# A transformer layer on one core: the first batch's routing put inside the last eight attention heads

## The chip, the cores and the metric

The kernel runs on one core of a Trainium2 chip, all of it in float32 or float32r except small bfloat16 counting matrices. The metric is the device time of one execution in microseconds. Engines are named as the profile names them: PE is TensorE, DVE VectorE, ACT ScalarE, POOL GpSimd, SP SyncE.

## The reference

Two batches of 2048 tokens, 256 wide. First attention (16 heads of 16, with a decay over distance and keys and values rebuilt from a latent), then a feed-forward part with two shared experts and sixteen routed ones, of which each token takes two.

```python
x = x + _layernorm(attn(_layernorm(x)))
x = x + _layernorm(ffn(_layernorm(x)))
# attn
scores = jnp.einsum('bhqd,bhkd->bhqk', qh, k_rec) / math.sqrt(d)
decay = jnp.exp(-LAMBDA_DECAY * jnp.abs(t[:, None] - t[None, :]))
attn = jax.nn.softmax(scores * decay[None, None, :, :], axis=-1)
out = jnp.einsum('bhqk,bhkd->bhqd', attn, v_rec)   # ... @ W_o
# ffn
out = jnp.einsum('tnm,nmd->td', jax.nn.silu(gs) * us, wd_s)      # shared
probs = jax.nn.softmax(flat @ router_w, axis=-1)
weights, indices = jax.lax.top_k(probs, TOP_K)                  # normalised to 1
h = jax.nn.silu(g) * u * comb[:, :, None]                        # routed
out = out + jnp.einsum('tem,emd->td', h, wd_r)
```

## The kernel before

Three parts follow each other: a prologue (norm, weights, values, keys and queries), 32 heads (n = 0 to 31, the first batch is n = 0 to 15), and a second part that routes and computes the feed-forward layer. Between the heads and the second part all engines meet at a barrier.

**A head** has 16 steps s, each of 128 keys. PE makes the scores of a step in two halves of four PSUM banks' ring (`scores`, L771), DVE multiplies the diagonal chunk with a mask (L660), ACT takes the exponentials (L855), and PE forms the products with the values two steps later (`products`, L787) into one of two accumulator banks (6 and 7, by turns). In eight of 16 steps one chunk of 512 queries is so far away that 0.5 (1 + t)^2 + 0.5 stands for its exponential: DVE reads it (`read_far`, L668), POOL squares and scales it (`far_probs`, L626, L628), and ACT then works on half the width there. The last head alone has no such far chunks. Heads n < 24 come in pairs whose first also projects the keys and queries of a later head (`project`, L746; `prepare` on DVE). After each head DVE copies the accumulator out (L694) and SP stores it.

**A block** is 512 tokens, r = 0 to 7, four to a batch. Its steps, named by the letters that the order list uses: T1 scales the attention's sums (DVE, L1812), Y projects them with W_o (PE, L1852), S1, N1 norm them and add x (DVE, POOL's power L1920), S2, N2 norm again (DVE, POOL, ACT L1905), T2 transposes (PE, L1856), LG makes the router's logits (PE, L1861), EX and TP pick the top two, RK counts ranks (PE), PL and CA place them, SC scatters the rows to DRAM (POOL, indirect DMA, L2269, two calls for each of four tiles). Then U, H, D, Z are the shared experts (PE L2398, L2401, L2416; ACT's SiLU L2318; DVE L2497), and TB and FR build tables over all tokens of a batch. `("P", b, i)` is the routed experts' pipeline: SP fetches pair i + 4 of row tiles (L2217) and PE turns pair i + 1 (L2428) and multiplies (L2446, L2464). `LA` and `LX` are SP's loads for a block. The list `ORDER` names these steps, and each engine walks it in order, taking those that concern it; nothing else orders the second part.

Before, block 0 alone is partly inside the last head (n = 31, `end`): Y in steps 10 and 11, statistics in 12 to 14, T2 in step 15, LG behind the head. Blocks 1 to 4 are routed behind the heads, between the shared experts of blocks 0 to 3. `set_flag` and `partition_all_reduce` (POOL, L646) test whether inputs stay in bounds.

## Time and profile before

| what | value |
|---|---|
| median of 3 runs | 1372.25 us (1370.71 to 1381.06) |
| the profiled execution | 1368.08 us, of which its span is 1364.5 us |
| PE, DVE, ACT, POOL busy | 91%, 53%, 76%, 47% |
| mean granted clock | 0.96 |

The span is the time from the first to the last instruction of the profiled execution. Busy shares are averages over parts that differ: the heads end near 1001 us, and the windows below show each stretch by itself.

### The profile page before, as it was taken

Reading aid. Unit: us, or ns where it says so; the run is one execution under the profiler, and the core shown is the slowest. Engines: PE = TensorE matmul, PEld = TensorE weight load, DVE = VectorE, ACT = ScalarE, POOL = GpSimd, SP = SyncE. Lnnn points to the kernel's source line nnn. Section 1 sums busy time; section 2 is a strip of 40 time slices with the busy share of each in tenths; the row PEclk is TensorE's granted clock in tenths of the full one; section 3 lists DMA queues with packets and bytes.
Section 4 is the critical chain, followed back from the end, with each engine's and each line's share of the span. In section 5 each row is a group of like instructions: output and inputs, shape, how many; then the busy total and the mean of one; then the engine's idle time right before and its main releaser. Section 6 shows DMA issues by size and latency. Waiting matters only on the chain. (4 is left out here: it accounts for less than half of the span.)

```text
span 1364.5 us, 23703 instructions
## 1 busy us (share of the span) xinstructions
PE 1238.6 (91%) x7920; PEld 501.3 (37%) x7921; DVE 722.8 (53%) x1924; ACT 1040.4 (76%) x1403; POOL 640.0 (47%) x745
## 2 busy tenths in 40 slices
PE   7989999999999999999999999999969576789881
PEld 4722222222222222222222222222336365657540
DVE  5644545455454554545545444444344766676664
ACT  4579898998989989899898999999834333544532
POOL 3535454544545445445455544555015543325574
PEclk9989999999999999999999999999979887899986
DMA  8876677557766657666565855665753335558833
GB/s 209 292 185 152 165 165 226 129 150 224 168 164 135 163 133 179 165 152 163 133 161 152 177 110 120 148 137 119 166 142 116 109 120 178 166 179 247 256 120 98
DMA packets 123468, 220.79 MB, mean 162 GB/s; under 512 B 35216, under 2 KB 76816, under 8 KB 115088
## 3 DMA queue, kind: packets, MB, share of 16 engines
q1 hardware_dynamic: 115920, 201.19, 58.1%
q0 software_dynamic: 6144, 16.79, 3.8%
q10 hardware_dynamic: 1280, 1.25, 0.4%
q8 instruction: 67, 1.10, 0.4%
q14 instruction: 57, 0.47, 0.1%
HBM read 151.78 MB, written 71.57 MB: 164 GB/s over the span
## 5 line engine op out<-in xcount | busy, mean ns | idle before, releaser
L855 ACT ACTIVATE work<-ps 128x1024 f32<-128x1024 f32 (+1 forms) x1024 | 854.3, 936 | 66.9 <-PE ps L771 36.4
L787 PE MATMUL ps<-work 128*32 128x512 f32 x4096 | 547.4, 607 | 1.0
L626 POOL TENSOR_TENSOR work<-work 128x512 f32<-128x512 f32 x248 | 258.2, 1041 | 362.9 <-DVE work L668 361.4
L771 PE MATMUL ps<-Q_st,K_st 64*128 64x512 f32 x2048 | 386.8, 452 | 8.8 <-POOLq L616 5.3
L771 PEld LDWEIGHTS ps<-Q_st,K_st 64*128 64x128 f32 x2048 | 168.7, 185 | 450.4 <-ACT work L855 399.9
L660 DVE TENSOR_TENSOR ps<-ps,small 128x256 f32<-128x256 f32 (+1 forms) x512 | 184.5, 360 | 270.3 <-PE ps L771 270.1
L668 DVE TENSOR_SCALAR work<-ps 128x512 f32<-128x512 f32 x248 | 171.1, 690 | 206.5 <-PE ps L771 206.5
L628 POOL TENSOR_SCALAR work<-work 128x512 f32<-128x512 f32 x248 | 163.5, 659 | 21.7
L787 PEld LDWEIGHTS ps<-work 128*32 128x32 f32 x4096 | 81.8, 108 | 169.9 <-issue 169.9
L2287 POOL DMA_INDIRECT xT<-y_dram,decay x64 | 66.6, 1040 | 59.1 <-DMA xT<-y_dram,decay 29.8
L2269 POOL DMA_INDIRECT xs_dram<-part,decay x64 | 70.2, 1097 | 48.6 <-DMA xs_dram<-part,decay 20.3
L2446 PE MATMUL ps<-stack,work 128*128 x384 | 54.0, 286 | 0.2 <-DVE work L2509 0.2
L2446 PEld LDWEIGHTS ps<-stack,work 128*128 128x128 f32 x384 | 49.7, 202 | 0.9 <-issue 0.9
L2428 PE MATMUL ps<-ident,work 128*128 128x128 f32 x192 | 32.2, 292 | 18.1 <-DMA work<-xs_dram 11.5
L746 PE MATMUL ps<-xT,w_unit 128*128 128x512 f32 x96 | 47.6, 618 | 0.0
L2504 DVE COPY work<-ps 128x512 f32<-128x512 f32 x48 | 33.0, 687 | 26.9 <-PE ps L2428 26.0
L2416 PE MATMUL ps<-decay,work 128*128 128x256 f32 x128 | 35.0, 428 | 12.9 <-DVE work L2497 12.9
L2331 ACT ACTIVATE decay<-ps 128x128 f32<-128x128 f32 x48 | 13.2, 275 | 40.7 <-PE ps L2446 40.5
L611 POOL COPY work<-V_all 128x256 f32<-128x256 f32 x31 | 12.4, 399 | 62.3 <-PE ps L787 61.3
L2353 ACT ACTIVATE work<-work,small 128x256 f32<-128x256 f32 x32 | 16.9, 590 | 32.1 <-POOL small L2295 31.9
L1920 POOL TENSOR_TENSOR small<-small 128x4 f32<-128x4 f32 x8 | 8.9, 1113 | 67.3 <-DVE small L1950 67.3
L2464 PE MATMUL ps<-stack,work 64*128 x96 | 35.4, 451 | 5.0 <-ACT work L2345 4.6
(183 smaller groups left out, 1091.8 us busy)
## 6 DMA issues: line engine op xcount, KB each, us to landing
K_st<-halves_dram SPq DMA_DIRECT2D x248, 256.0 KB, 6.0
Q_st<-halves_dram SPq DMA_DIRECT2D x248, 128.0 KB, 6.2
halves_dram<-work SPq DMA_DIRECT2D x56, 512.0 KB, 3.9
work<-xs_dram SPq DMA_DIRECT2D x96, 128.0 KB, 2.6
y_dram<-work SPq DMA_DIRECT2D x48, 256.0 KB, 2.7
work<-in_L_attn_x SPq DMA_DIRECT2D x16, 512.0 KB, 5.2
sums_dram<-work SPq DMA_DIRECT2D x32, 256.0 KB, 7.7
halves_dram<-K_st SPq DMA_DIRECT2D x8, 512.0 KB, 4.4
```

The source lines that it names most:

```text
L626: nc.gpsimd.tensor_tensor(p, p, p, ALU.mult).then_inc(s_["far_sq"], 1)
L628: nc.gpsimd.tensor_scalar(p, p, 0.5, 0.5, ALU.mult, ALU.add).then_inc(s_["far_sb"], 1)
L660: nc.vector.tensor_tensor(own, own, mended, ALU.mult).then_inc(s_["masked"], 1)
L668: nc.vector.tensor_scalar(probs[:, probs_of(turn, s), chunk(c)], ps[:, half_of(turn, s, 0) + c % 2], SCALE, 1.0, ALU.mult, ALU.add).then_i ...
L746: m = nc.tensor.matmul(ps[:, bank], w_unit[:, which, k], xT[:, k, at:at + CH] if isinstance(at, int) else xT[:, k, bass.ds(at, CH)], start ...
L771: m = nc.tensor.matmul(ps[:, half_of(turn, s, k) + c % 2], K_st[tile, par, a, kt * P:(kt + 1) * P], Q_st[tile, par, a, half * CH:(half + 1 ...
L787: m = nc.tensor.matmul(ps[STRIP * c:STRIP * (c + 1), ACC + par], Vg[:, par, kt], probs[:, probs_of(turn, s), chunk(c)], start=s == 0, stop ...
L855: nc.scalar.activation(probs[:, probs_of(turn, s), chunks[0] * CH:(chunks[-1] + 1) * CH], src, ACT.Exp, scale=SCALE).then_inc(s_["exp_done ...
L2269: nc.gpsimd.indirect_dma_start(xs_dram[r // 4], bass.IndirectOffsetOnAxis(ap=at, axis=0), xn[r % 2][:, j], None).then_inc(put_done[r % 2][ ...
L2287: nc.gpsimd.indirect_dma_start(yg[n % 2][:, j, i], None, y_dram[b], bass.IndirectOffsetOnAxis(ap=at, axis=0)).then_inc(fetched(n, j, i), 16)
L2446: m = nc.tensor.matmul(ps[:, GU[g % 2], at:at + P], xsT[:, g % 2, k, a], w_gu[:, k * NE * P:(k + 1) * NE * P][:, bass.ds(experts[i][a], P) ...
L2464: nc.tensor.matmul(ps[:, DOWN[0], 0:D], hT[0:MR, g % 2], w_dr[0:MR, bass.ds(experts[i][0] * 2, D)], start=True, stop=True)
```

## The change

With `ROUTED_AT` = 24, the pairs of heads (24, 25), (26, 27), (28, 29), (30, 31) each carry one block r = 0 to 3 of the first batch. In the first head of a pair stand RK of the block before (step 3), Y (steps 5 and 7), first statistics, norm and sum (8 to 14) and POOL's first power; in the second the second statistics (0 to 3), POOL's factors and the second norm (steps 5 and 7, now on POOL), T2 (9 and 11), LG (12), the exponentials and the picks (13 to 15). Weights and ranks of block r - 1 and the eight scatter calls of block r - 1 are spread over the next pair. What ACT copied out of PSUM there DVE now does (`take`). The last head gets its far chunks on DVE and POOL. POOL's reduction moves from the last head into head 26, step 10. The loads go out on SP from head 23 on. Block 3's ranks and scatter, and blocks 4 and on, stay behind the heads, where the list's beginning is new and `LA` of the next block stands behind `Y` everywhere.

```diff
+                    if n == ROUTED_AT - 1:
                         wait(sp, "rd_out", 16 * H)
                         wait(sp, "w", NPAIR - PPU)
                         wait(sp, "proj_ps", PREPS)
                         wait(sp, "prep_sb", PREPS)
-                        first_block["sync"](sp)
+                        first_block["router_constants"](sp)
+                        first_block["load_sums"](sp, 0)
+                        first_block["load_x"](sp, 0)
...
+                    if n == ROUTED_AT + 2:
+                        first_block["shared_constants"](sp)
+                    if n > ROUTED_AT and par:
+                        if not end:
+                            first_block["load_sums"](sp, (n - ROUTED_AT + 1) // 2)
+                        first_block["load_x"](sp, (n - ROUTED_AT + 1) // 2)
...
+                    r = (n - ROUTED_AT) // 2
+                    for s in range(NSTEP):
+                        if s == 2 and par == 0 and prep:
+                            wait(pool, "proj_ps", 2 * it)
+                            weights((it // PPU + 1) % KD)
+                        if n == ROUTED_AT + 2 and s == 10:
+                            wait(pool, "prep_sb", PREPS)
+                            nc.gpsimd.tensor_tensor(after_bd, bound[:, 0:1], bound[:, 1:2], ALU.mult)
+                            nc.gpsimd.partition_all_reduce(bound_all, bound, P, bass.bass_isa.ReduceOp.max).then_inc(bd_all, 1)
+                        if r >= 0 and par == 0 and s == 11:
+                            first_block["first_factors"](pool, r)
+                        if r >= 0 and par == 1 and s == 5:
+                            first_block["second_factors"](pool, r)
+                        if r >= 0 and par == 1 and s == 7:
+                            first_block["second_norm"](pool, r)
+                        far_probs(turn, n, s, order)
+                        call = {7: 0, 9: 1, 11: 2, 13: 3, 15: 4}.get(s) if par == 0 else {1: 5, 3: 6, 9: 7}.get(s)
+                        if r >= 1 and call is not None:
+                            first_block["scatter"](pool, r - 1, call // 2, call % 2)
...
+            def routing_ahead(r, par, s):
+
+                f = first_block
+                if r >= 1 and par == 0 and s == 4:
+                    f["ranks"](dve, r - 1)
+                if r >= 0 and par == 0 and s in (6, 8):
+                    f["take"](dve, r, f["Y"] + (s - 6) // 2)
+                if r >= 0 and par == 1 and s in (10, 12):
+                    f["take"](dve, r, f["T2"] + (s - 10) // 2)
+                if r >= 0 and par == 1 and s == 13:
+                    f["logits"](dve, r)
+
+            def routing_behind(r, par, s):
+
+                f = first_block
+                if par == 0:
+                    if r >= 1 and s == 0:
+                        f["top_weights_1"](dve, r - 1)
+                    if r >= 1 and s == 1:
+                        f["top_weights_2"](dve, r - 1)
+                    if r >= 1 and s == 3:
+                        f["carry_on"](dve, r - 1)
+                    if r == 0 and s == 4:
+                        f["router_constants_in"](dve)
+                    if s == 4:
+                        f["scale"](dve, r)
+                    if r >= 1 and s == 6:
+                        f["rows"](dve, r - 1)
+                    if s == 8:
+                        f["sums_1"](dve, 0, r, (0, 1))
+                    if s == 10:
+                        f["sums_1"](dve, 0, r, (2, 3))
+                        f["moments_1"](dve, r)
+                    if s == 12:
+                        f["first_norm"](dve, r, (0, 1, 2))
+                    if s == 13:
+                        f["first_norm"](dve, r, (3,))
+                    if s == 14:
+                        f["first_sum"](dve, r)
+                else:
+                    if s == 0:
+                        f["sums_1"](dve, 1, r, (0, 1))
+                    if s == 1:
+                        f["sums_1"](dve, 1, r, (2, 3))
+                    if s == 3:
+                        f["moments_2"](dve, r)
+                    if s == 14:
+                        f["top_picks_1"](dve, r)
+                    if s == 15:
+                        f["top_picks_2"](dve, r)
...
+                if s == 0 and n > ROUTED_AT:
+                    r, odd = divmod(n - 1 - ROUTED_AT, 2)
+                    first_block["drained"](pe, r, first_block["LG"] if odd else first_block["Y"] + 1)
...
+                        r = (n - ROUTED_AT) // 2
+                        if r >= 0 and s == 3:
+                            wait(pe, "o_sb", n)
+                        if r == 0 and par == 0 and s == 5:
+                            first_block["router_constants_in"](pe)
+                        if r >= 1 and par == 0 and s == 3:
+                            first_block["router"](pe, r - 1, first_block["RK"])
+                        if r >= 0 and par == 0 and s in (5, 7):
+                            first_block["router"](pe, r, first_block["Y"] + (s - 5) // 2)
+                        if r >= 0 and par == 1 and s in (9, 11):
+                            first_block["router"](pe, r, first_block["T2"] + (s - 9) // 2)
+                        if r >= 0 and par == 1 and s == 12:
+                            first_block["router"](pe, r, first_block["LG"])
...
-                            chunks = [c for c in (2 * half, 2 * half + 1) if (last and par) or c != FAR_CHUNK.get(kt)]
+                            chunks = [c for c in (2 * half, 2 * half + 1) if c != FAR_CHUNK.get(kt)]
...
+                        if n > ROUTED_AT and par and s == 12:
+                            first_block["exps"](act, (n - ROUTED_AT) // 2)
...
+    if by_rows:
+        ORDER = [("DN", 0), ("TP", 3, 1), ("U", 0, 0), ("RK", 3), ("PL", 3), ("TB", 0, 0), ("TB", 0, 1), ("SC", 3, 0), ("TB", 0, 2), ("TB", 0, 3), ("H", 0, 0), ("U", 0, 1),
...
-    ORDER = ([("DN", 0)] if by_rows else []) + [step for part_ in ORDER for step in ([part_, ("RD", 0)] if part_ == ("CA", 0) and by_rows else [part_])]
+    if by_rows:
+        kept = [step for step in ORDER if step[0] != "LA" or step[1] == 4]
+        ORDER = [later for step in kept for later in ([step, ("LA", step[1] + 1)] if step[0] == "Y" else [step])]
     uses = {"T1": () if by_rows else (T1, T1 + 1), "Y": (Y, Y + 1), "T2": (T2, T2 + 1), "LG": (LG,), "RK": (RK,)}
-    ROUTED_FIRST = range(Y if by_rows else T1, RK)
-    sequence = [(0, u) for u in ROUTED_FIRST]
+    if by_rows:
+        ROUTED_FIRST = [(r - 1 if u == RK else r, u) for r in range(QC) for u in (RK, Y, Y + 1, T2, T2 + 1, LG) if r or u != RK]
+    else:
+        ROUTED_FIRST = [(0, u) for u in range(RK)]
+    sequence = list(ROUTED_FIRST)
...
+            return R if ROUTED_FIRST[i][1] in (T2, T2 + 1, LG) or not by_rows else R + 1
...
+    def take(dve, r, use):
+
+        i = turn[(r, use)]
+        dve.wait_ge(r_ps, i + 1)
+        bank = ps[:, bank_of(i)]
+        if use < T2:
+            h = 2 * (use - Y)
+            e = nc.vector.tensor_copy(y[:, h:h + 2], bank.rearrange("p (j d) -> p j d", j=2))
+        else:
+            e = nc.vector.tensor_copy(xT[:, use - T2, chunk_at(r)], bank)
+        e.then_inc(r_cp, 1)
...
+    def second_norm_pool(pool, r):
+
+        if r >= 2:
+            for i in range(2):
+                pool.wait_ge(put_done[r % 2][i], 16 * CT * (r // 2))
+        for j in range(CT):
+            i_ = nc.gpsimd.tensor_scalar(xn[r % 2][:, j], x1_of(r)[:, j], rstd[1][:, j:j + 1], shift2[:, j:j + 1], ALU.mult, ALU.add)
+        i_.then_inc(xn_sb, 1)
...
+    def few_calls(pool, done, t, i):
+        if t >= 0:
+            n = t // CT
+            pool.wait_ge(done[n % 2][i], 16 * (CT * (n // 2) + t % CT + 1))
+
+    def scatter_call(pool, r, j, i):
+        if j == 0 and i == 0:
+            pool.wait_ge(zero_in, 16 * B)
+            pool.wait_ge(put_sb, r + 1)
+            pool.wait_ge(xn_sb, r + 1)
+        few_calls(pool, put_done, r * CT + j - 1, i)
+        at = put_at[:, r * CT + j, i:i + 1]
+        nc.gpsimd.indirect_dma_start(xs_dram[r // 4], bass.IndirectOffsetOnAxis(ap=at, axis=0), xn[r % 2][:, j], None).then_inc(put_done[r % 2][i], 16)
...
```

PE, steps with block work in them: the rows are scores of a step (Q_st, K_st), products (32x512), and W_o's projection Y (w_qk,work). Before, in the last head:

```order
L771 MATMUL ps<-Q_st,K_st 128x512 x4
L787 MATMUL ps<-work 32x512 x4
L1852 MATMUL ps<-w_qk,work 128x256 x4
L771 MATMUL ps<-Q_st,K_st 128x512 x4
L787 MATMUL ps<-work 32x512 x4
L1852 MATMUL ps<-w_qk,work 128x256 x4
L771 MATMUL ps<-Q_st,K_st 128x512 x4
```

After, in head 26, steps 3 to 8 (the `decay` products are block 0's RK):

```order
L1941 MATMUL ps<-decay 128x32
L1941 MATMUL ps<-decay 128x16
L832 MATMUL ps<-Q_st,K_st 128x512 x4
L851 MATMUL ps<-work 32x512 x4
L832 MATMUL ps<-Q_st,K_st 128x512 x4
L851 MATMUL ps<-work 32x512 x4
L1924 MATMUL ps<-w_qk,work 128x256 x4
L832 MATMUL ps<-Q_st,K_st 128x512 x4
L851 MATMUL ps<-work 32x512 x4
L832 MATMUL ps<-Q_st,K_st 128x512 x4
L851 MATMUL ps<-work 32x512 x4
```

Y has moved from the last head into the first head of each pair, with RK of the block before ahead of it.

POOL around its reduction (L646, now L653): far operations are L626 and L628 (now L633, L635), L1920 (now L2030) is the first power. Before, at the end of head 30 and in head 31:

```order
L626 TENSOR_TENSOR work<-work 128x512
L628 TENSOR_SCALAR work<-work 128x512
L645 TENSOR_TENSOR small<-small 128x1
L646 ISA
L646 ISA small<-small 128x2
L1920 ISA
L1920 TENSOR_TENSOR small<-small 128x4
L1925 TENSOR_TENSOR small<-small 128x4
L1927 TENSOR_TENSOR small<-small 128x4
```

After, in head 26, with scatter calls (L2021):

```order
L2021 DMA xs_dram<-part,decay 32768x256
L633 TENSOR_TENSOR work<-work 128x512
L635 TENSOR_SCALAR work<-work 128x512
L2021 DMA xs_dram<-part,decay 32768x256
L652 TENSOR_TENSOR small<-small 128x1
L653 ISA
L653 ISA small<-small 128x2
L2030 ISA
L2030 TENSOR_TENSOR small<-small 128x4
L633 TENSOR_TENSOR work<-work 128x512
L635 TENSOR_SCALAR work<-work 128x512
L2021 DMA xs_dram<-part,decay 32768x256
```

The reduction and the power, behind which nothing of the heads was queued, now have far operations behind them.

PE, beginning of the second part: up products of the shared experts (xT,w_qk and xT,w_unit), down products (decay,work), and projections of later blocks (w_qk,work). Before:

```order
L1852 MATMUL ps<-w_qk,work 128x256 x8
L1865 MATMUL ps<-decay 128x64
L1869 MATMUL ps<-decay 128x48
L1869 MATMUL ps<-decay 128x32
L1869 MATMUL ps<-decay 128x16
L2398 MATMUL ps<-xT,w_qk 128x512 x2
L2401 MATMUL ps<-xT,w_unit 128x512 x2
L2398 MATMUL ps<-xT,w_qk 128x512 x2
L2401 MATMUL ps<-xT,w_unit 128x512 x2
L2416 MATMUL ps<-decay,work 128x256 x4
L1852 MATMUL ps<-w_qk,work 128x256 x8
```

After:

```order
L2568 MATMUL ps<-xT,w_qk 128x512 x2
L2571 MATMUL ps<-xT,w_unit 128x512 x2
L1937 MATMUL ps<-decay 128x64
L1939 MATMUL ps<-decay 128x64
L1941 MATMUL ps<-decay 128x48
L1941 MATMUL ps<-decay 128x32
L1941 MATMUL ps<-decay 128x16
L1945 MATMUL ps<-decay 128x16
L1947 MATMUL ps<-decay 128x16 x4
L2568 MATMUL ps<-xT,w_qk 128x512 x2
L2571 MATMUL ps<-xT,w_unit 128x512 x2
L2586 MATMUL ps<-decay,work 128x256 x8
```

The projection of block 1 is gone, and shared experts stand back to back.

SP, where the routed pipeline begins: L1806 and L1808 (now L1878 and L1880) are `LA` of block 7, L2217 (now L2396) are fetches of row tiles.

```order
L2217 ISA
L2217 DMA work<-xs_dram 128x256
L2217 ISA
L2217 DMA work<-xs_dram 128x256
L1806 DMA work<-sums_dram 128x1x512
L1808 DMA work<-rden_dram 128x1x512
L1806 DMA work<-sums_dram 128x1x512
L1808 DMA work<-rden_dram 128x1x512
L2217 ISA
L2217 DMA work<-xs_dram 128x256
L2217 ISA
L2217 DMA work<-xs_dram 128x256
```

```order
L2396 ISA
L2396 DMA work<-xs_dram 128x256
L2396 ISA
L2396 DMA work<-xs_dram 128x256
L2380 TENSOR_LOAD decay
L2396 ISA
L2396 DMA work<-xs_dram 128x256
L2396 ISA
L2396 DMA work<-xs_dram 128x256
L1878 DMA work<-sums_dram 128x1x512
L1880 DMA work<-rden_dram 128x1x512
L1878 DMA work<-sums_dram 128x1x512
```

The load for block 7 stood ahead of the fetches of pairs 3 and 4, and now stands behind both.

## Rows read from the trace of the kernel before

**Rows 1.** Windows; busy us per engine (instructions), granted clock, DMA share, GB/s.

```profile
870.00:950.00 80.00, 79.91 (x578) 23.11 (x576) 34.13 (x78) 79.16 (x97) 40.73 (x52) 1.00 0.59 130
1001.00:1115.70 114.70, 85.11 (x352) 59.74 (x348) 70.39 (x298) 39.88 (x65) 49.92 (x47) 0.85 0.37 118
1115.70:1136.60 20.90, 9.80 (x70) 8.83 (x70) 9.79 (x33) 9.69 (x17) 9.87 (x9) 0.85 0.44 128
```

**Rows 2.** Timeline of VectorE: start, duration us; accumulator copies L694, one per head.

```profile
658.29 0.68 DVE L694 COPY work<-ps 128x512 f32<-128x512 f32 x1
...
689.38 0.68 DVE L694 COPY work<-ps 128x512 f32<-128x512 f32 x1
...
716.11 0.68 DVE L694 COPY work<-ps 128x512 f32<-128x512 f32 x1
...
961.18 0.68 DVE L694 COPY work<-ps 128x512 f32<-128x512 f32 x1
...
1001.16 0.69 DVE L694 COPY work<-ps 128x512 f32<-128x512 f32 x1 [9.90 <-PE ps L787]
```

**Rows 3.** Timeline of TensorE in heads 19 and 20: products, then a projection.

```profile
646.17 1.06 PE L787 MATMUL ps<-work 128*32 128x512 f32 x8
...
667.26 1.98 PE L746 MATMUL ps<-xT,w_unit 128*128 128x512 f32 x4
```

**Rows 4.** Timeline of TensorE in the last head.

```profile
976.38 1.99 PE L1852 MATMUL ps<-w_qk,work 128*128 128x256 f32 x8
...
994.67 1.08 PE L1856 MATMUL ps<-ident,part 128*128 128x128 f32 x4 [5.78 <-ACT part L1905]
...
1001.01 1.96 PE L1861 MATMUL ps<-small,xT 128*128 128x16 f32 x16
```

**Rows 5.** Timeline of GpSimd in the last head.

```profile
958.02 0.20 POOL L645 TENSOR_TENSOR small<-small 128x1 f32<-128x1 f32 x1
964.94 0.37 POOL L646 PARTITION_ALL_REDUCE small<-small  x1 [6.72 <-issue]
```

**Rows 6.** Timeline of GpSimd: second far operation, alone and in the projected head.

```profile
644.64 0.62 POOL L628 TENSOR_SCALAR work<-work 128x512 f32<-128x512 f32 x1
...
673.29 1.01 POOL L628 TENSOR_SCALAR work<-work 128x512 f32<-128x512 f32 x1
```

**Rows 7.** Timeline of VectorE beside the second of those.

```profile
673.14 0.68 DVE L685 CAST work<-work 128x1024 fp32r<-128x1024 f32 x1
```

**Rows 8.** Scatter calls by their line, GpSimd: duration ns min/median/max; landings.

```profile
L2269 POOL DMA_INDIRECT xs_dram<-part,decay x64: 954/961/2029, 1017.0 to 1210.0; - x64
...
DMA to landing us min/median/max: 2.4/2.9/6.7
```

**Rows 9.** Groups by line, VectorE, 1001 to 1137 us; busy us, mean ns, idle before.

```profile
L1812 DVE TENSOR_TENSOR work<-work 128x1024 f32<-128x1024 f32 x6 | 7.3, 1222 | 1.9 <-PEq L545 1.8
...
L1955 DVE TENSOR_SCALAR part<-part,small 128x256 f32<-128x256 f32 x20 | 7.0, 412 | 6.7 <-POOL small L1920 6.5
...
L2045 DVE TENSOR_TENSOR decay<-decay 1x720 f32<-1x720 f32 x1 | 0.9, 897 | 0.0
```

**Rows 10.** Timeline of TensorE after the heads.

```profile
1051.19 1.89 PE L2416 MATMUL ps<-decay,work 128*128 128x256 f32 x8
...
1054.62 1.96 PE L2398 MATMUL ps<-xT,w_qk 128*128 128x512 f32 x4
...
1058.14 1.88 PE L2398 MATMUL ps<-xT,w_qk 128*128 128x512 f32 x4
...
1092.11 1.94 PE L1856 MATMUL ps<-ident,part 128*128 128x128 f32 x8 [8.99 <-ACT part L1905]
...
1109.69 5.40 PE L2416 MATMUL ps<-decay,work 128*128 128x256 f32 x16 [5.82 <-DVE work L2497]
```

**Rows 11.** Timeline of TensorE at the second part's first stall.

```profile
1136.59 1.11 PE L2428 MATMUL ps<-ident,work 128*128 128x128 f32 x4 [9.60 <-DMA work<-xs_dram]
```

**Rows 12.** Chain that ended last, there: start us, us, what.

```profile
1128.83 7.71 DMA work<-xs_dram
```

More of the change, by code:

```diff
@@ L711, in pair @@
                     idle = ACC + 1 - par
+                    r = (n - ROUTED_AT) // 2
                     for s, kt in enumerate(NATURAL if first and par == 0 else MIXED):
-                        if kt in FAR_CHUNK and not (last and par):
+                        if r >= 0:
+                            routing_ahead(r, par, s)
+                        if kt in FAR_CHUNK:
                             read_far(first, 2 * third + par, n, s, kt)
@@ L804, in pair @@
                         for k in range(2):
-                            scores(first, turn, n, s, k, order, not end)
+                            scores(first, turn, n, s, k, order, True)
                         if s >= 2:
-                            products(turn, n, s - 2, order, not end)
+                            products(turn, n, s - 2, order, True)
                         elif not (first and par == 0):
@@ L1876, in router, with drained @@
         m.then_inc(r_ps, 1)
+    def drained(pe, r, use):
+        taken(pe, turn[(r, use)] + 1)
+    def take(dve, r, use):
[8 more added lines that the diff above has]
+        e.then_inc(r_cp, 1)
     def copy_out(act, r, use):
@@ L1898, in second_norm @@
         act.wait_ge(sh2, r + 1)
-        if r == 1:
+        if r == 1 and not by_rows:
             act.wait_ge(x1_kept, 1)
@@ L2313, in silu @@
             def silu(r, h):
[L2314 removed]
+                if r == 0 and h == (1 if by_rows else 0):
                     act.wait_ge(*after["read"])
@@ L2554, in result @@
                 dve.wait_ge(zn_sb, q + 1)
-                if n == 0:
+                if n == 0 and not by_rows:
                     dve.wait_ge(x1_kept, 1)
```

150 lines of the change are left out of this document (78 added, 72 removed), and 5 rows, old and new, of the table ORDER.

## Prediction

> **What bounds the kernel now.** I read the windows first, since the busy shares of the whole hide three different parts. In the ordinary heads, the first row of [rows 1], PE is busy 79.9 of 80 us and ACT 79.2; DVE has 34 us and POOL 41 us of work. Both DVE and POOL could carry more, PE and ACT nothing for free. Behind the heads the second row shows another machine: in 114.7 us PE has 85.1 us of records, ACT 39.9, and the mean granted clock is 0.85. Nothing is full there; the blocks' steps wait for each other. The third row is the beginning of the routed pipeline, where PE has 9.8 us of work in 20.9.
>
> The length of a head is the distance of two accumulator copies [rows 2]: 716.11 - 689.38 = 26.73 us for an ordinary head, 689.38 - 658.29 = 31.09 us when a projection of keys and queries is in it, and 39.98 us from the copy in the last head (961.18) to the one behind it. The projected head is the model for what the change does. It holds two insertions of 1.98 us on PE [rows 3] and some 7.5 us of extra DVE pieces, and costs 4.36 us: 3.96 for PE, 0.4 for all that DVE delays. So an insertion on PE costs its own length, and DVE work costs little as long as it stands near one.
>
> **What the change takes away at the end of the heads.** The last head is long because ACT computes all chunks, because Y and LG stand in it, and because T2 waits 5.78 us for ACT's norm [rows 4]. An ordinary head ends without that: 26.73 us from copy to copy, less about 2.5 us because the last copy need not wait for two steps of scores of a next head. That is 24 against 40, minus 15 us (bounds 13 and 16). LG (1.96 us, the last of rows 4) leaves the way as well and is counted below.
>
> **What it adds to PE in the heads.** Y: 1.99 us for each half [rows 4], two of them, 4.0. T2: a half has half the matmuls of a half of Y, each with half the columns, which makes 0.5 us; it took 1.08 behind its wait [rows 4], and I take 0.6, 1.2 for both. LG 1.9. RK four or five tiny products, estimated 0.3. That is 7.4 us a block, and 29 us for four (RK of block 3 is not among them). It is all on the path, since PE is full.
>
> **What it adds on DVE.** For a block: scale 1.22 us, norm 4 x 0.35 = 1.4 [rows 9], the sum with x about as long as the scale, 8 statistics and four PSUM copies (0.68 each, as L694 in rows 2), and some 25 short ones; I estimate 16 us, on top of 23 in two heads (34.13 per 80 us), in about 63 us. It fits, but in pieces of up to 1.4 us which delay a mask or a far chunk by as much, and several (first norm, first sum, statistics) have no insertion on PE beside them. The projected head lost 0.4 us to half as much DVE work; I take 1.3 us a pair, 5 in all (bounds 1 and 14).
>
> **What it adds on POOL.** First the reduction. It starts at 964.94, 6.72 us after its turn had come, and lasts 0.37 [rows 5]. In the last head nothing stood behind it. Now the far operations of head 26 do, and the products of that step wait for them. An ordinary far chunk is ready at 644.64 + 0.62 = 645.26 [rows 6] and its products start at 646.17 [rows 3], so 0.9 us are spare, and POOL idles some 1.6 of every 3.3 us (40.73 of 80 busy, rows 1). 7.1 - 0.9 - 1.6 leaves 4.6 us, taken as 5 (bounds 3 and 12: the trace cannot show whether going back costs such a wait again, since POOL's next work came 20 us later). Then the scatter calls: 0.96 us each in the median, 2.03 at most [rows 8]. A far chunk takes 1.7 us, so that both fill 2.7 to 3.7 of the 3.3 us of two steps, and with a power or the second norm in the same steps POOL is over them. I take 1 us for each of the three pairs with scatters (bounds 0 and 9).
>
> The end of the heads thus moves by -15 + 29 + 5 + 5 + 3 = +27 us.
>
> **POOL against DVE.** One far operation took 1.01 us where it takes 0.62 alone [rows 6]; it ran beside DVE's cast from SBUF to SBUF [rows 7]. As a mechanism of this kernel: the new norms and sums of DVE also read and write SBUF, and could hold up each far chunk and each scatter call beside them by about 0.4 us; some 12 such meetings a pair are 5 us, 20 in four, if none fell in idle time. The Trainium skill ("SBUF — State Buffer", section "SBUF: two separate sides") states the rule behind it: VectorE in a two-port mode and GpSimd take one port pair by exclusive lock, and GpSimd then cannot write descriptors either. By that rule the sum's POOL terms would be larger; the trace agrees on the far operation.
>
> **What it saves behind the heads.** The path there, from its rows. A block change costs about 2.5 us after PE's last work. Half an up product of a shared expert (L2398 and L2401) is 1058.14 - 1054.62 = 3.5 us, a half of the down product 1.8 [rows 10]. In the new order:
> - two halves U and RK of block 3: 7.5 us, to 10 us after the heads' end;
> - the downs then wait for DVE, which must place block 3 and build the tables (six operations of 0.9 us as L2045 in rows 9, and some 5 us of short ones) before its part H: until about 18, 8 us of idle PE, and with it the half clock for part of the downs: to 24;
> - then back to back U1, Y4, D1, U2, Y5, T2, D2, LG, U3, RK: 7 + 3.6 + 3.6 + 7 + 3.6 + 1 + 3.6 + 1.8 + 7 + 0.3 = 38.5 us, 1.4 for copies out of the banks between, 3.5 of wait for block 3's H, 3.6 for D3: to 71;
> - 3 us for clock falls and a late load.
>
> That makes 74 us until the pipeline's first transposes, which come 114.7 us after 1001.0 now: -41 us (bounds -55, if PE only did its work; -21, if all waits stay and only the 21 us of Y, T2 and LG of the first blocks go). What goes besides these are waits such as 8.99 us for ACT's norm and 5.82 us for DVE [rows 10].
>
> **SP's queue.** The pipeline then stalls 9.60 us for a fetch [rows 11]. The chain shows why: the load for block 7 waits for Y of block 6 on PE, and the fetch behind it on SP is issued only at 1128.8 and takes 7.71 us [rows 12]. In the new order the fetch is ahead. Another wait may take part of it: -9 us (bounds -2, -12).
>
> **Sum.** +27 - 41 - 9 = -23 us on the profiled execution's 1368.1, hence 1345. That execution lies 4.2 us below the median of the runs (1372.25) and 2.6 below the fastest; I forecast 1347. Check from the other side: PE idles 5.8 us ahead of T2 in the last head, 114.7 - 85.1 = 30 and 20.9 - 9.8 = 11 us in the two stretches behind [rows 1, 4], and losing the low clock (0.15 of 115 us) gives up to 17 more. Some 64 us are all there is to win; I leave about 40 of them in waits.
>
> **Rivals.**
> - The heads take it back: POOL becomes the bound of heads 26 to 31. It is the case of the paragraph on POOL against DVE, or of calls that cost 2 us: 24 calls with 0.9 us each past the idle time make about the same +20, hence 1367, no change. For: the row of 1.01 us, and that POOL has no time left in these steps. Against: the median call of 0.96 us, and that PE's insertions give POOL 29 us more.
> - Slower: a scatter call waits on POOL for the call two before it to have landed, with far operations queued behind. The calls are two steps apart, so that one has 6.7 us. Landing took up to 6.7 us here, with the DMA less busy (0.37) than in heads (0.59, rows 1), where each head's keys come in one burst. From about 8 us on, every call in the burst stalls PE; at 10 us 24 calls lose about 2 us each, +48: 1393.
> - The saving is smaller: the chains of blocks 4 and 5 still set the end of that stretch, 94 us long instead of 74: 1367.
> - More: the DVE and POOL terms are hidden, and the second part does its work at full clock in 62 us: -8 - 12 - 2 = -22 more, 1325.
>
> **How the numbers follow.** Main case 0.58, 1335 to 1358; heads take it back 0.11; slower 0.08; smaller saving 0.11; more 0.12. The range leaves out the slower case and part of the last: 1325 to 1369. A measurement here tells about 1% from no change, so faster means below 1358.5: 0.58 + 0.12 and a bit of the two small ones, 0.72; same 0.20; slower 0.08.
>
> **What the profile after would show.** Copies 26.7 + 3 to 5 us apart in heads 24 to 31, and head 26 some 5 us longer than head 28; no wait of PE before T2 in the last head; a gap of PE of about 8 us soon after the barrier, ended by DVE; up and down products without the 5 to 9 us gaps; no 9.6 us wait for a fetch; the first routed transposes 74 us behind the heads. It would be wrong if far operations became what PE waits for in every pair, or if the stretch behind the heads stayed over 90 us.

## The result, and the profile after

The changed kernel takes 1363.07 us, median of 7 runs (1360.73 to 1367.54). The kernel before took 1374.13 us in the same session (7 runs, 1369.87 to 1381.06). The ratio is 0.9927, 95% interval [0.9908, 0.9947]: 7 to 13 us less, where 23 to 25 were forecast. The sign was right and the size was missed by more than half. The sum below is made between the two profiled executions, stretch by stretch. Their spans differ by 2.1 us only (1364.5 and 1362.4), since the profiled execution of before (1368.08 us) lay below all seven timed ones and that of after (1367.54) was the slowest of its seven.

**The heads.** VectorE's accumulator copies are L709 now and answer to [rows 2]; the columns are start and duration, and the distance of two is a head.

```profile
746.94 0.68 DVE L709 COPY work<-ps 128x512 f32<-128x512 f32 x1
780.95 0.68 DVE L709 COPY work<-ps 128x512 f32<-128x512 f32 x1
814.29 0.68 DVE L709 COPY work<-ps 128x512 f32<-128x512 f32 x1
844.29 0.68 DVE L709 COPY work<-ps 128x512 f32<-128x512 f32 x1
890.95 0.68 DVE L709 COPY work<-ps 128x512 f32<-128x512 f32 x1
922.03 0.68 DVE L709 COPY work<-ps 128x512 f32<-128x512 f32 x1
953.33 0.68 DVE L709 COPY work<-ps 128x512 f32<-128x512 f32 x1
984.44 0.68 DVE L709 COPY work<-ps 128x512 f32<-128x512 f32 x1
1015.76 0.68 DVE L709 COPY work<-ps 128x512 f32<-128x512 f32 x1
1044.28 0.69 DVE L709 COPY work<-ps 128x512 f32<-128x512 f32 x1 [1.37 <-PE ps L851]
```

Heads 27 to 30 take 31.1 to 31.3 us, each 4.3 to 4.6 over an ordinary head. The last takes 28.5, where it took 39.98. Two stand out: head 26 (844.29 to 890.95) with 46.7 us, and head 23 (746.94 to 780.95) with 34.0, though head 23 holds no step of the routing. The heads end at 1044.28 instead of 1001.16, 43 us later; 27 were forecast.

Head 26 holds POOL's reduction. GpSimd there, the answer to [rows 5], and TensorE beside it:

```profile
863.27 0.20 POOL L652 TENSOR_TENSOR small<-small 128x1 f32<-128x1 f32 x1
869.10 0.37 POOL L653 PARTITION_ALL_REDUCE small<-small  x1 [5.63 <-issue]
876.62 1.05 POOL L2030 TENSOR_TENSOR small<-small 128x4 f32<-128x4 f32 x1 [7.14 <-issue]
877.66 1.03 POOL L633 TENSOR_TENSOR work<-work 128x512 f32<-128x512 f32 x1
878.79 0.62 POOL L635 TENSOR_SCALAR work<-work 128x512 f32<-128x512 f32 x1
```

```profile
879.55 1.94 PE L851 MATMUL ps<-work 128*32 128x512 f32 x8 [13.02 <-POOL work L635]
881.42 1.22 PE L832 MATMUL ps<-Q_st,K_st 64*128 64x512 f32 x4
882.57 1.93 PE L851 MATMUL ps<-work 128*32 128x512 f32 x8
```

POOL waits 5.63 us for the reduction, and 7.14 us again before the next ordinary operation. PE stands 13.02 us for the far chunk behind that, and when it starts again its products take 1.94 us where they took 1.06 [rows 3]: the granted clock is at its lower level, 1.2 GHz, after the pause (0.56 in the mean of this window, in the columns of [rows 1]).

```profile
866.00:884.00 18.00, 4.99 (x24) 1.11 (x22) 5.66 (x8) 4.16 (x5) 6.95 (x8) 0.56 0.02 7
```

The reduction (L653) and the power behind it (L2030) each have a record of their own on POOL's sequencer (the numbers are the count, the duration in ns, and the start in us):

```profile
L2030 POOLq MODIFY_POOL_CONFIG  x2: 83/83/83, 869.4 to 869.5; - x2
```
```profile
L653 POOLq MODIFY_POOL_CONFIG  x2: 25/25/25, 863.4 to 863.4; - x2
```

The other seven powers of L2030 have no such record, and POOL waits ahead of them for VectorE alone. So the 7.14 us belong to the way back from the reduction and not to the power.

Head 23 is the head in which SP issues block 0's loads. VectorE waits 8.52 us for the denominators of head 22, with a far chunk's read (L683) queued behind, and PE waits for that:

```profile
778.84 0.25 DVE L715 RECIPROCAL small<-small 128x16 f32<-128x16 f32 x1 [8.52 <-DMA small<-sums_dram]
779.01 0.63 DVE L683 TENSOR_SCALAR work<-ps 128x512 f32<-128x512 f32 x1
```

```profile
779.78 0.79 PE L832 MATMUL ps<-Q_st,K_st 64*128 64x512 f32 x2 [6.72 <-DVE work L683]
780.50 1.93 PE L851 MATMUL ps<-work 128*32 128x512 f32 x8
```

On SP's queue the loads for block 0 stand from 757 to 761 us, the store of the sums behind them, and the load of the denominators, which needs the store's landing, 11.5 us later:

```profile
756.84 0.41 SPq L2274 DMA_DIRECT2D w_qk<-in_L_attn_W_o  x1
...
760.96 0.46 SPq L1896 DMA_DIRECT2D work<-in_L_attn_x  x1
761.47 2.97 SPq L563 DMA_DIRECT2D rden_dram<-small  x1
764.48 1.55 SPq L551 DMA_DIRECT2D sums_dram<-work  x1
775.97 0.32 SPq L559 DMA_DIRECT2D small<-sums_dram  x1
```

**Behind the heads.** The windows that answer to the first three of [rows 1], in the same columns: heads 27 and 28, the stretch behind the heads, the pipeline's beginning.

```profile
890.94:953.33 62.39, 61.32 (x437) 21.14 (x429) 39.42 (x114) 54.05 (x66) 40.67 (x50) 1.00 0.64 153
1044.28:1115.70 71.42, 57.56 (x198) 35.90 (x199) 37.02 (x122) 20.54 (x33) 15.98 (x16) 0.90 0.43 115
1115.70:1137.56 21.86, 16.34 (x110) 13.90 (x108) 14.65 (x60) 9.55 (x18) 6.93 (x7) 0.92 0.55 170
```

The second row is the stretch forecast as 74 us: 71.4. It was 114.5 before (1001.16 to 1115.7), and it ends at 1115.70, to a tenth where it ended before. PE idles 13.9 us in it instead of 29.6. TensorE's gaps there, the answer to [rows 10], are the one forecast (8 us soon after the barrier, ended by VectorE) and small ones:

```profile
1061.08 3.35 PE L2586 MATMUL ps<-decay,work 128*128 128x256 f32 x7 [7.84 <-DVE work L2667]
...
1110.46 5.41 PE L2586 MATMUL ps<-decay,work 128*128 128x256 f32 x16 [2.26 <-DVE work L2667]
```

The stall of 9.60 us [rows 11] is gone. The groups of routed transposes follow one another, and the first wait among them is 1.67 us:

```profile
1115.70 0.60 PE L2598 MATMUL ps<-ident,work 128*128 128x128 f32 x4
1117.64 0.60 PE L2598 MATMUL ps<-ident,work 128*128 128x128 f32 x4
1124.21 0.60 PE L2598 MATMUL ps<-ident,work 128*128 128x128 f32 x4
1125.74 0.63 PE L2598 MATMUL ps<-ident,work 128*128 128x128 f32 x4
1131.16 1.09 PE L2598 MATMUL ps<-ident,work 128*128 128x128 f32 x4 [1.67 <-DVE work L2674]
```

So the change moved 43 us from behind the heads into them at almost no gain, and what it won is mostly SP's stall.

### The profile page after: what moved, and what is told of

Read it like the earlier page. It is cut to its first block and busy times, and to the rows that moved or that the text cites. A ratio compares the mean times of both kernels' runs of the same rounds, so it can differ in the third digit from the quotient of the medians.

```text
span 1362.4 us, 23752 instructions
## 1 busy us (share of the span) xinstructions
PE 1242.5 (91%) x7920; PEld 499.5 (37%) x7921; DVE 748.3 (55%) x1948; ACT 1016.1 (75%) x1364; POOL 656.0 (48%) x777
## 5 line engine op out<-in xcount | busy, mean ns | idle before, releaser
L851 PE MATMUL ps<-work 128*32 128x512 f32 x4096 | 549.9, 609 | 16.7 <-POOL work L635 14.9
L633 POOL TENSOR_TENSOR work<-work 128x512 f32<-128x512 f32 x256 | 266.3, 1040 | 373.5 <-DVE work L683 371.8
L832 PE MATMUL ps<-Q_st,K_st 64*128 64x512 f32 x2048 | 389.5, 454 | 15.4 <-DVE work L683 7.8
L832 PEld LDWEIGHTS ps<-Q_st,K_st 64*128 64x128 f32 x2048 | 168.3, 186 | 446.5 <-ACT work L922 379.9
L683 DVE TENSOR_SCALAR work<-ps 128x512 f32<-128x512 f32 x256 | 176.5, 689 | 184.8 <-PE ps L832 184.8
L635 POOL TENSOR_SCALAR work<-work 128x512 f32<-128x512 f32 x256 | 168.2, 657 | 22.5
L2021 POOL DMA_INDIRECT xs_dram<-part,decay x64 | 67.7, 1058 | 46.5 <-DVE decay L2183 20.4
L2508 ACT COPY small<-stack 64x256 f32 x48 | 19.3, 402 | 26.2 <-PE ps L2635 25.3
```

The source lines that it names most:

```text
L633: nc.gpsimd.tensor_tensor(p, p, p, ALU.mult).then_inc(s_["far_sq"], 1)
L635: nc.gpsimd.tensor_scalar(p, p, 0.5, 0.5, ALU.mult, ALU.add).then_inc(s_["far_sb"], 1)
L683: nc.vector.tensor_scalar(probs[:, probs_of(turn, s), chunk(c)], ps[:, half_of(turn, s, 0) + c % 2], SCALE, 1.0, ALU.mult, ALU.add).then_i ...
L832: m = nc.tensor.matmul(ps[:, half_of(turn, s, k) + c % 2], K_st[tile, par, a, kt * P:(kt + 1) * P], Q_st[tile, par, a, half * CH:(half + 1 ...
L851: m = nc.tensor.matmul(ps[STRIP * c:STRIP * (c + 1), ACC + par], Vg[:, par, kt], probs[:, probs_of(turn, s), chunk(c)], start=s == 0, stop ...
L2021: nc.gpsimd.indirect_dma_start(xs_dram[r // 4], bass.IndirectOffsetOnAxis(ap=at, axis=0), xn[r % 2][:, j], None).then_inc(put_done[r % 2][ ...
```

## Experiments

After the comparison of the traces I held two things to have eaten the gain: that POOL pays for the reduction on both sides of it (theory A), and that block 0's loads in head 23 hold up the denominators of head 22 (theory B). The rivals were that both only move a wait, that the heads part is worth its 43 us anyway, and that SP's order does not matter by itself. All kernels were timed beside the kernel before. In those called "late reduction" the reduction stands behind block 7's last scatter call, and the flag is set at the end of VectorE's stream.

**1. The reduction out of the heads.**

```diff
-  if n == ROUTED_AT + 2 and s == 10:   # POOL, head 26
-      ... tensor_tensor(after_bd, ...); partition_all_reduce(bound_all, ...)
-  if n == ROUTED_AT + 3 and s == 5:    # DVE, head 27
-      set_flag()
+  # POOL, behind ("SC", 7, 3)
+  after["reduce_bound"](pool)
+  # DVE, behind the last step
+  after["set_flag"](dve)
```

> The changed kernel with one part moved: POOL's reduction of the bounds, and the flag made from it, go from head 26 to behind the last scatter call of block 7, where POOL idles about 16 us. Theory A (the reduction costs POOL a wait of 5.6 us on the way in and one of 7.1 us on the way back, and head 26 pays both, 15 us with PE's low clock behind it): head 26 takes 31 us from copy to copy instead of 46.6, its end and the kernel's come 15 us earlier, ratio to the kernel before about 0.982. Rival B (head 26 is long because scatter calls, a power and the far operations fill POOL, and the reduction adds only its first wait): head 26 still takes 39 us or more, ratio about 0.988. If the 13 us behind block 7 delay the gathers, ratio 0.992 although head 26 is short.

Measured: 1352.26 us against 1373.61, ratio 0.9862 [0.9835, 0.9889]. Head 26 takes 31.29 us instead of 46.7; head 23 keeps its wait (33.3 us). Behind the last scatter call the reduction falls into POOL's idle time ahead of the gathers, and the first of these is released by a transfer of `y_dram`, not by the reduction:

```profile
1183.77 0.36 POOL L936 TENSOR_TENSOR small<-small 128x1 f32<-128x1 f32 x1
1189.86 0.37 POOL L937 PARTITION_ALL_REDUCE small<-small  x1 [5.74 <-issue]
1199.95 1.19 POOL L2454 DMA_INDIRECT xT<-y_dram,decay  x1 [9.71 <-DMA y_dram<-work]
```

The place of one operation of 0.37 us costs 15.4 us in head 26. Of these, 9 to 10 come through in the medians (0.9862 against 0.9927), which about doubles the gain of the change. The forecast was right for the head and too high for the whole (0.982); where the other 5 or 6 us go is taken up at the end of the next section.

**2. Block 0's loads behind the denominators.**

```diff
   if n >= 1: store_sums(n - 1); load_denominators(n - 1)
+  if n == ROUTED_AT - 1:   # taken from ahead of the stores
+      router_constants; load_sums(0); load_x(0)
```

> The changed kernel with one part moved: in head 23 the loads of W_o, the router's weights and constants and block 0's sums and x go behind the store of head 22's sums and the load of its denominators on SP. Theory A (DVE's reciprocal at the start of head 24 waits 8.5 us for denominators that stood behind 2 MB of loads, and far reads and masks behind it on DVE wait too): the wait is gone, 7 us less, ratio about 0.987. Rival B (it is the DMA engines' load, not the order): the wait moves to head 24's keys or to block 0's scale, PE idles there about as long, ratio about 0.993.

Measured: 1358.21 us, ratio 0.9903 [0.9877, 0.9929]. Head 23 falls to 26.73 us, so the stall there is gone, but head 24 takes 36.11 instead of 33.34. Block 0's own data now comes late for `scale`, and Y waits on PE:

```profile
785.25 3.65 PE L1924 MATMUL ps<-w_qk,work 128*128 128x256 f32 x8 [3.55 <-DVE work L1884]
```

The cost is real in the trace, and more than a third of it moved: 7.3 us gained, 2.8 given back. In the medians it is not clear of the changed kernel, whose interval [0.9908, 0.9947] overlaps this one; the result lies halfway between the two forecasts.

**3. Both.**

> Both moves together. If each cost stands by itself, the sum: heads end at about 1021 us of the span instead of 1044, ratio about 0.977 (22 us below the changed kernel). If the second part gives back what the heads win (its end hangs on transfers of the gathers, not on its start), ratio 0.985 or more.

Measured: 1352.23 us, ratio 0.9847 [0.9822, 0.9872]. The heads end 2.5 us earlier than in experiment 1 (1023.2 against 1025.7), which the medians do not show. The forecast of 0.977, for savings that add up, missed; the measured ratio is that of its rival.

**4. The kernel before with only SP's order changed.**

```diff
+  kept = [step for step in ORDER if step[0] != "LA" or step[1] <= 5]
+  ORDER = [later for step in kept for later in
+           ([step, ("LA", step[1] + 1)] if step[0] == "Y" and step[1] >= 5 else [step])]
```

> The kernel before with one part of the change alone: the loads for block 7 stand behind Y of block 6 in the list, so that SP fetches row tiles of pairs 3 and 4 ahead of them. My prediction gave this 9 us. Theory A (the 9.6 us of PE's wait come back in full): ratio 0.993. Theory B (the pipeline's later pairs wait for blocks 5 to 7, for transfers and for gathers, and give most of it back, as the changed kernel's pairs did, 10.9 us ahead at pair 3, 5.6 at pair 20): 2 to 5 us, ratio 0.996 to 0.999.

Measured: 1364.24 us, ratio 0.9938 [0.9916, 0.996], by the ratio 8.5 us less than before (9.4 by the medians), for a change of where the loads of block 6 and of block 7 are issued. The stall of [rows 11] is gone; the transposes are turned at 1118.50, 1121.54, 1128.15 and 1129.67 us. The term of -9 stands, and this edit alone gives nearly all that the whole change gives.

**5. The changed kernel once more.**

> The changed kernel once more, as it is, timed on the same chip as the kernels that follow. Expected: about 1363 us against about 1373 for the kernel before, ratio 0.992 to 0.995. It also gives a second profile: the first one came from an execution at the upper end of its runs (1367.5) while the one of before came from the lower end (1368.1 of 1369.9 to 1381), so that the pair of profiles shows a smaller difference (some 2 us of span) than the medians (11 us). If that is only which execution was profiled, the second profile has the same copies (head 26 46 to 47 us, heads 27 to 30 31 us, heads' end 1044) and differs in the second half of the program. If instead something in the heads varies, the copies themselves move.

Measured: 1361.86 us against 1371.87, ratio 0.9931 [0.9916, 0.9945]. Again the profile came from the slowest of its runs. Heads 26 to 30 are as in the first profile (46.3, 31.1, 31.3, 31.1, 31.3). Head 23 takes 32.1 us and head 24 32.5 instead of 34.0 and 33.3, so the wait for denominators varies by 1 to 2 us. Over the five profiles with this order on SP (here, the first, experiments 1, 6 and 7) head 23 takes 5.4 to 7.3 us more than an ordinary head. The heads end at 1041.1. The pipeline of the first batch, from first to last transposes, takes 168.3 us at a mean granted clock of 0.93, against 165.9 at 0.94 in the first profile.

**6. The changed kernel with LA of block 7 in its old place.**

```diff
-  kept = [... if step[0] != "LA" or step[1] == 4]
+  kept = [... if step[0] != "LA" or step[1] in (4, 7)]
-  ([step, ("LA", step[1] + 1)] if step[0] == "Y" else [step])
+  ([step, ("LA", step[1] + 1)] if step[0] == "Y" and step[1] != 6 else [step])
```

> The changed kernel with one part undone: the loads for block 7 stand where they stood before, behind Y of block 6 in the order of T1, ahead of the fetches of the pipeline's first pairs, and wait for Y of block 6 with the fetches behind them. The experiment on the kernel before, with only these loads moved, gained 8.5 to 9.4 us, nearly all that the whole change gives. Theory: the rest of the change (heads +43, stretch behind them -43) is worth nothing by itself, so this gives 1371 to 1374, ratio 0.998 to 1.001. Rival: the loads' place matters only in the order of before; in the new order Y of block 6 is early enough or the pipeline's first transposes wait for something else, and this kernel keeps 1363.

Measured: 1369.04 us (12 runs), ratio 0.9978 [0.996, 0.9995]. The stall is back:

```profile
1131.87 1.11 PE L2598 MATMUL ps<-ident,work 128*128 128x128 f32 x4 [9.40 <-DMA work<-xs_dram]
```

SP's order is worth 7.2 us in the new kernel (1369.04 - 1361.86; 6.4 by the ratios). Everything else in the change, four blocks in eight heads and a new beginning behind them, is worth 3 us as it was written (0.7 to 5.5 by the interval).

**7. Two reductions in a row.**

```diff
+  pool.wait_ge(bd_all, 1)
+  nc.gpsimd.partition_all_reduce(bound_all, bound, P, ...).then_inc(bd_all, 1)
```

The flag on VectorE waits for the second one.

> The changed kernel with the reduction over the partitions in head 26 done twice in a row on POOL (the same input, the same output, the second behind the first), nothing else. Taking the reduction out of the heads shortened head 26 by 15.4 us, of which the trace shows 0.37 for the operation, 5.6 to 6.7 ahead of it and 7.1 ahead of the operation behind it. Theory A1 (the cost is that POOL goes into and comes back from another mode, once per stay): a second one in the same stay costs 0.4 to 1 us: head 26 47 to 48 us, 1364. Rival A2 (each reduction costs its own 13 us, whatever stands beside it): head 26 about 60 us, 1375 to 1377. Rival A3 (the first part is paid each time, the way back once): about 53 us, 1369.

Measured: 1361.22 us, ratio 0.9927 [0.9908, 0.9947], the same as with one. Head 26 takes 46.97 us. GpSimd:

```profile
868.61 0.37 POOL L653 PARTITION_ALL_REDUCE small<-small  x1 [6.21 <-issue]
869.08 0.35 POOL L655 PARTITION_ALL_REDUCE small<-small  x1
877.10 1.05 POOL L2032 TENSOR_TENSOR small<-small 128x4 f32<-128x4 f32 x1 [7.66 <-issue]
```

The second costs 0.47 us. It is the way into this kind of operation and the way back that cost, 6.2 and 7.7 us here, once for each stay. The Trainium skill ("GPSIMD Engine Reference", section "2.1 Instruction dispatch") says that the first call of a freshly loaded kernel pays a load of about 6 us, which no instruction of the profile shows. The rows agree for the way in: it takes 5.5 to 6.7 us wherever the reduction stands. They show that the way back to ordinary operations costs more than the way in, 6.7 to 7.7 us in the five profiles with the reduction in head 26.

**8. Stores first, then block 0's loads, then the denominators** (late reduction).

```diff
+  store_reciprocals(n - 2); store_sums(n - 1)
   if n == ROUTED_AT - 1: router_constants; load_sums(0); load_x(0)
-  store_reciprocals(n - 2); store_sums(n - 1)
   load_denominators(n - 1)
```

> The late reduction as in the version with the reduction behind the scatter calls, and in head 23 a middle order on SP's queue: first the store of the reciprocals and the store of the sums, then the loads for block 0 (constants, sums, reciprocals, x), then the load of the denominators, which has to wait for the landing of the stored sums anyway. Theory B (what costs is that the denominators of head 22 stand behind the issue of block 0's loads, or block 0's loads behind the wait for the sums' landing): both are nearly avoided, head 23 about 27 to 28 us and head 24 about 32, so heads end 5 to 7 us earlier than with the late reduction alone, 1346 to 1349 where that gave 1352. Rival B1 (what costs is the transfers themselves, 16 engines busy with block 0's loads when the denominators are asked for): head 23 stays at 33 us, 1352. Rival B2 (gains in the heads are lost again behind them, as with both edits together, whose heads ended 2.5 us earlier at the same median): heads' end earlier, time 1352.

Measured: 1354.64 us, ratio 0.9888 [0.9872, 0.9904]. The form of theory B that blamed the order of issue fell, and its rival B1 held. The stored sums landed in 7.1 us, the denominators were asked for from 764.24 on, ten us earlier than in experiment 1, and came later still:

```profile
779.86 0.26 DVE L712 RECIPROCAL small<-small 128x16 f32<-128x16 f32 x1 [9.36 <-DMA small<-sums_dram]
```

It is neither the time of issue on SP nor the store's landing; it is the 2.05 MB (256 + 16 + 240 KB of constants, four times 256 KB, 512 KB of x) that travel ahead: the load of x, issued at 761.91, lands 16.7 us later, at 778.6, and the last of the denominators 1.3 us behind it. The window of these loads in the changed kernel, in the columns of [rows 1], has a DMA share of 0.97 at 207 GB/s, and 2.05 MB alone at that rate are about 10 us; the 3 MB of head 24's keys and queries, issued just before, share the same engines:

```profile
757.00:770.00 13.00, 13.00 (x100) 3.82 (x96) 5.02 (x11) 12.90 (x17) 6.30 (x8) 1.00 0.97 207
```

**9. Half of the bytes ahead** (late reduction; `load_sums` ahead of the stores, constants and x behind the denominators).

```diff
   if n == ROUTED_AT - 1:
-      router_constants; load_sums(0); load_x(0)
+      load_sums(0)
   store_reciprocals; store_sums; load_denominators
+  if n == ROUTED_AT - 1:
+      router_constants; load_x(0)
```

> The late reduction, and in head 23 only the loads of block 0's sums and reciprocals (four, 1.0 MB) stand ahead of the stores; the constants and x (1.0 MB) stand behind the load of the denominators. In the earlier versions 2.05 MB ahead held the denominators back until the invert waited 7.85 us for them, and with the stores issued first, but the 2.05 MB ahead of the denominators, it still waited 9.36 us. Theory B1 (what costs is the bytes of the transfers ahead, at some 210 GB/s, whatever the order of issue): half the bytes give about half the delay, 5 us less, so the invert waits 2 to 4 us, head 23 is 28 to 30 us instead of 33.3, scale does not wait, heads' end 3 to 5 us earlier than with the late reduction alone, about 1347 to 1350 (ratio 0.982 to 0.985). Rival B3 (any large load ahead of the denominators costs the same, since they stand behind the last packet of all): head 23 stays at 33, ratio 0.986.

Measured: 1349.12 us, ratio 0.9828 [0.98, 0.9856]. The wait halves with the bytes, and head 23 takes 28.88 us:

```profile
773.13 0.25 DVE L712 RECIPROCAL small<-small 128x16 f32<-128x16 f32 x1 [3.68 <-DMA small<-sums_dram]
```

From the first of these issues to that of the denominators' load it is 7.6 us with nothing ahead (experiment 3), 14.6 with 1.05 MB (here), 18.4 with 2.05 MB (experiment 1). This time does not grow in proportion: the first half adds 7.0 us, the second 3.8. It is the part of it that outlasts the slack of VectorE's wait that is halved.

**10. Stores ahead of the keys** (late reduction; block 0's loads behind the denominators).

```diff
+  if n == ROUTED_AT - 1: store_reciprocals(n - 2); store_sums(n - 1)
   load_halves(...)        # keys and queries of head 24
   load_denominators(n - 1)
+  if n == ROUTED_AT - 1: router_constants; load_sums(0); load_x(0)
```

> The late reduction, and in head 23 the two stores stand ahead of the loads of head 24's keys and queries, the load of the denominators right behind these, and then all loads of block 0 (2.05 MB). The landing of the stored sums (7.1 us) passes while the keys are issued, so that block 0's loads are issued at 760 instead of 766 and nothing large is ahead of the denominators but the keys. With both edits together before, head 23 had 26.75 us and head 24 34.93, with 3.33 us of DVE's wait for block 0's reciprocals ahead of scale and 2.5 of PE behind it. Theory B1: head 23 stays at 26.7 to 27.5, head 24 falls to 31 to 32, heads' end at 1019 to 1021 against 1023.2 and 1025.7, ratio 0.981 to 0.984. Rival: the keys' 6 MB ahead of the denominators delay them in turn, as they stand in the same queue: the invert waits again, head 23 29 us or more, ratio 0.985 or more.

Measured: 1346.97 us, ratio 0.9828 [0.9802, 0.9854], the fastest kernel here and about 14 us faster than the changed one by the ratios. Ahead of the keys the stored sums land in 2.1 us, where they took 7.1 behind the keys (experiments 3 and 8) and 9.4 to 11.5 with block 0's loads ahead too (the changed kernel in both profiles, experiments 1, 6, 7 and 9). The rival, that the keys ahead delay the denominators, is half true: their loads take 7.6 us to land, but VectorE needs them only at 769.88 and does not wait. Head 23 takes 26.72 us and head 24 32.34, and the heads end at 1020.2. What is left is 2.29 us of VectorE's wait for block 0's reciprocals, 1.5 of them on PE:

```profile
769.88 0.24 DVE L716 RECIPROCAL small<-small 128x16 f32<-128x16 f32 x1
...
779.12 1.23 DVE L1888 TENSOR_TENSOR work<-work 128x1024 f32<-128x1024 f32 x1 [2.29 <-DMA work<-rden_dram]
```

Experiments 9 and 10 can't be told apart by their times.

## Why the prediction was wrong in its size

**The step that failed is the price of POOL's reduction**: "7.1 - 0.9 - 1.6 leaves 4.6 us, taken as 5 (bounds 3 and 12: the trace cannot show whether going back costs such a wait again ...)". Going back does cost such a wait: 5.63 in, 0.37, 7.14 back, 13.02 us of PE's idle time, and about 2.4 more behind it, which is the lower clock: two groups of products take 1.94 and 1.93 us instead of 1.06, two of scores 1.22 and 1.09 instead of 0.73. Head 26 lost 15.4 us (experiment 1), 10.4 more than the sum held and beyond its upper bound, which had no term for the clock. The question had been asked and both prices written down; the choice went by the way in, because that was the one of which there was a row. In [rows 5] the reduction stood where nothing followed it, so its second half cost nothing and showed as no wait. A trace of it was there: the power behind it (L1920) had its own MODIFY_POOL_CONFIG at 965.3, right behind the reduction, though it started only at 985.11, when VectorE had its input ready.

**A term was missing**: block 0's loads on SP in head 23. The prediction counted the edit on SP's queue at the second part's beginning, and not the one ahead of the stores. 2.05 MB ahead of a 256 KB store and the 2 KB loads that wait for it cost head 23 7.3 us (34.01 - 26.73), 5.4 to 7.3 over five profiles, shown by experiments 2, 8, 9 and 10. The price of the transfers was in the trace of before: with keys alone the DMA share is 0.59 [rows 1], and these come in one burst, as the rival on scatter landings had it.

**What held.** The last head went from 39.98 to 28.52 us: 24 by the forecast, and its share of the insertions (T2 1.2, LG 1.9, DVE and calls the rest). With the reduction and the loads taken out, heads 24 to 31 add 20.8 us (24: 6.6; 25: 3.3; 26: 4.5; 27 to 30: 17.9; the last: -11.5). The sum for the same was -15 + 29 + 5 + 3 = 22. 20.8 + 15.4 + 7.3 gives the 43 that were measured. Some 1 us of head 24's 6.6 belongs to the loads as well, since it falls to 5.6 in experiment 10. The stretch behind the heads was forecast as 74 us with an 8 us gap at its beginning; it took 71.4 with one of 7.84. SP's order was forecast as -9 and measured as -8.5 and -7.2.

**The sum with the measured terms**: -23 + 10.4 for the reduction + 7.3 for the loads - 1.2 for the other heads - 2 for the stretch behind them = -8.5 us; the ratio says -10.

**What stays open.** The lead of 10.9 us at the fourth group of transposes (1125.74 against 1136.59) is 1.7 at the last. The pipeline of the first batch takes 165.9 and 168.3 us at a granted clock of 0.94 and 0.93 in the two profiles of the changed kernel, and 161.8 and 161.1 at 0.96 in experiments 7 and 4, with the same or nearly the same steps. Experiment 10 ends its heads 24 us earlier than the changed kernel and gains 14 by the ratios; its pipeline takes 170.1 us at 0.94. Experiment 1 ends them 18.5 us earlier and gains 9 to 10. Between the profiled executions nearly all of this arrives (the spans differ by 22.8 and 17.1 us), but these were the fastest ones of the two experiments and the slowest one of the changed kernel, so the profiles do not show where the medians lose it. The lower clock comes back behind waits there in some executions and not in others. No run here tells what decides it, nor whether an earlier start makes it likelier.

**The rivals.** "The heads take it back" gave nearly the right size (1367) for a wrong reason. POOL did not become the bound: its second far operation takes 615 to 651 ns in all 64 calls in heads 24 to 31, and PE's waits for it beside head 26 are below a microsecond. Nothing like the row of 1.01 us [rows 6] came back in these heads. Scatter calls took 1.11 us in the mean there. The Trainium skill ("SBUF — State Buffer", section "SBUF: two separate sides") states a lock on the port pair that VectorE and GpSimd share; the row of 1.01 us had agreed with it, and these 64 calls show none of it in their durations. "Slower", by landings of 8 us and more, did not come about: the median landing in these heads was 2.6 us, the longest 9.6, and POOL waited for none. "A smaller saving" was wrong, and "more" too.

## What to carry to other kernels

An operation that changes GpSimd's mode has a price on both sides, and the one on the far side shows only if something follows. Put it where POOL idles about as long anyway (15.8 us in experiment 1), and several of the kind together. When loads move, count the bytes that they put ahead of every small load that someone waits for, not only the instructions on the queue; a store whose landing is awaited belongs ahead of the bulk. And when a change has several parts, look for the one line that carries it: here the place of one or two blocks' loads gave 7 to 8.5 of 10 us, while the large rearrangement gave 3, and 15 once two small placements were mended (0.9938 against 0.9828).

## What the hardware showed that I had not expected

- GpSimd's way back from a partition reduction: 6.7 to 7.7 us in five profiles (7.14, 7.18, 6.66, 7.73, 7.66), beside 5.5 to 6.7 for the way in; a second reduction in the same stay 0.47 us.
- Loads of 2 KB behind 2.05 MB of others wait for them: asked for from 764.24 on, the last landed at about 779.8, up to 13.4 us after its issue, where the median in heads 26 to 31 of the changed kernel is 1.6 us.
- A 256 KB store of sums lands in 2.1 us ahead of a head's keys and in 7.1 us behind them.
- Two profiled executions of the same kernel differ by 2.4 us in the pipeline's stretch alone, and those of the changed kernel and of experiment 7, which is the same there, by up to 6.5 (168.3 and 161.8), with the granted clock at 0.93 to 0.96.
